# Six of eight kept stores issued by ScalarE, the first three sums made in pieces, and an earlier table load

## The diff under test

`keep` becomes a function of any engine. Of the eight kept blocks of an outer, GpSimd still stores A "21" and B "12" at product 4 of the outer before. The other six are issued by ScalarE after the `hi` pieces of products 0, 1 and 2 of the outer that uses them, each on semaphores of its own. Before, GpSimd issued "11" of both sides at product 3 of the outer before, and the rest from product 4 on to product 0. Loads wait for both sets of semaphores. In outer 0, S3 moves between the pieces of product 1, and T3, T2 and S2 are made in four pieces each, for which ScalarE waits one by one. Negations for outer 1 come half a product later in one more case. The bias loads move from ahead of ScalarE's first activation to after product 0, and the warm-up has 14 matmuls.

```diff
-WARM_UP = 20
+WARM_UP = 14
+KEPT_WITH = {0: [(0, "11"), (1, "11")], 1: [(0, "12"), (1, "21")], 2: [(1, "22"), (0, "22")]}
 NEG_ORDER = sorted((... NEG_AT[side, b][1]
-                    + (u == 1 and 2 < NEG_AT[side, b][1] < 7), ...
+                    + (u == 1 and NEG_AT[side, b][1] < 7), ...
+        def keep(eng, u, side, b):
+            if u >= OUTERS or not is_kept(u, side):
+                return
+            name = OUTER[u % len(OUTER)][side]
+            wait_loaded(eng, side, u, b)
+            eng.dma_start(source(u, side, name, b), slot(side, u, b)).then_inc(kept[by_scalar(side, b)][side][SLOT[side][u][b]], 16)
@@ gpsimd
                 if pos == 3:
                     add_term(v, 1, "22")
-                    keep(v, 0, "11")
-                    keep(v, 1, "11")
                 if pos == 4:
-                    keep(v, 1, "12")
-                    keep(v, 0, "21")
+                    keep(pool, v, 1, "12")
+                    keep(pool, v, 0, "21")
                     add_term(v, 0, "12")
                 if pos == 5:
                     add_term(v, 1, "21")
                     add_term(v, 0, "22")
-                    keep(v, 1, "22")
-                if pos == 6:
-                    keep(v, 0, "12")
-                if pos == 0 and u > 0:
-                    keep(u, 1, "21")
-                    keep(u, 0, "22")
@@ scalar, make_hi (the same for w with first_t2)
                 if q == 0 and k < KT - 1:
                     act.wait_ge(piece_loaded[0][k], 16)
-                elif q == 0 or k == 0:
+                elif q == 2 and k < KT - 1:
+                    act.wait_ge(first_s2, k + 1)
+                elif q in (0, 2) or k == 0:
                     wait_operand_a(u, pos)
@@ scalar
-            act.dma_start(b_enc_cols[:, :], b_enc[:, :]).then_inc(biases_loaded, 16)
-            act.dma_start(b_dec_cols[:, :], b_dec[:, :]).then_inc(biases_loaded, 16)
             for step in range(STEPS):
                 ...
+                if step < PRODUCTS:
+                    u, pos = divmod(step, POSITIONS)
+                    for side, b in KEPT_WITH.get(pos, []):
+                        keep(act, u, side, b)
+                if step == 0:
+                    act.dma_start(b_enc_cols[:, :], b_enc[:, :]).then_inc(biases_loaded, 16)
+                    act.dma_start(b_dec_cols[:, :], b_dec[:, :]).then_inc(biases_loaded, 16)
-                if step == 1:
+                if step == 4:
                     act.wait_ge(biases_loaded, 32)
@@ vector
+            def first_sums(k):
+                cols = slice(k * N, (k + 1) * N)
+                ...
+                dve.tensor_tensor(b12, b22, b12, ALU.subtract).then_inc(done, 1)
+                dve.wait_ge(done, made)
+                dve.tensor_tensor(b11, b12, b11, ALU.add).then_inc(w_summed if k == KT - 1 else first_t2, 1)
+                if k == 0:
+                    wait_loaded(dve, 0, 0, "22")
+                dve.tensor_tensor(a21, a22, g, ALU.subtract).then_inc(a_summed if k == KT - 1 else first_s2, 1)
@@ vector, program
+                        if k == 1 and step == 1:
+                            s3(u)
                     if step == 1:
-                        s3(u)
-                        t3(u)
-                        t2(u)
-                        s2(u)
+                        for k in range(KT):
+                            first_sums(k)
```

More of the change, by code:

```diff
@@ L133, with by_scalar @@
 BLOCKS = [A_BLOCKS, W_BLOCKS]
+def by_scalar(side, b):
+    return int(any((side, b) in blocks for blocks in KEPT_WITH.values()))
 def counts():
@@ L139, in counts @@
     for side, slots in ((0, A_SLOTS), (1, W_SLOTS)):
-        loads, adds, keeps = [0] * slots, [0] * slots, [0] * slots
+        loads, adds, keeps = [0] * slots, [0] * slots, [[0] * slots for _ in range(2)]
         for u in range(OUTERS):
@@ L148, in counts @@
                 terms[side, u, b] = adds[s]
-                kept_before[side, u, b] = keeps[s]
-                keeps[s] += 16 * is_kept(u, side)
-                kept[side, u, b] = keeps[s]
+                kept_before[side, u, b] = [keeps[by][s] for by in range(2)]
+                by = by_scalar(side, b)
+                keeps[by][s] += 16 * is_kept(u, side)
+                kept[side, u, b] = keeps[by][s]
     return first, terms_before, terms, kept, kept_before
@@ L159 @@
           (0, "12"): (-1, 8), (1, "21"): (-1, 9), (0, "22"): (-1, 10)}
-NEG_ORDER = sorted(((u + NEG_AT[side, b][0]) * 2 * POSITIONS + NEG_AT[side, b][1] + (u == 1 and 2 < NEG_AT[side, b][1] < 7), list(NEG_AT).index((side, b)), u, side, b)
+NEG_ORDER = sorted(((u + NEG_AT[side, b][0]) * 2 * POSITIONS + NEG_AT[side, b][1] + (u == 1 and NEG_AT[side, b][1] < 7), list(NEG_AT).index((side, b)), u, side, b)
                    for u in range(OUTERS) for side, b in NEG_AT if recipe(u, side)[1][1])
@@ L280, in build @@
         term_added = [[sem(f"a_term_added{i}") for i in range(A_SLOTS)], [sem(f"w_term_added{i}") for i in range(W_SLOTS)]]
-        kept = [[sem(f"a_kept{i}") for i in range(A_SLOTS)], [sem(f"w_kept{i}") for i in range(W_SLOTS)]]
+        kept_by_pool = [[sem(f"a_kept_by_pool{i}") for i in range(A_SLOTS)], [sem(f"w_kept_by_pool{i}") for i in range(W_SLOTS)]]
+        kept_by_act = [[sem(f"a_kept_by_act{i}") for i in range(A_SLOTS)], [sem(f"w_kept_by_act{i}") for i in range(W_SLOTS)]]
+        kept = [kept_by_pool, kept_by_act]
         stored = [{s: sem(f"stored{b}_{s}") for s in SUBS} for b in range(2)]
@@ L298, in build @@
         finished = sem("finished")
+        first_t3 = sem("first_t3")
+        first_t2 = sem("first_t2")
+        first_s2 = sem("first_s2")
         tail_loaded = sem("tail_loaded")
@@ L332, in wait_stored @@
                 eng.wait_ge(final_stored[b][s], final)
+        def keep(eng, u, side, b):
[4 more added lines that the diff above has]
+            eng.dma_start(source(u, side, name, b), slot(side, u, b)).then_inc(kept[by_scalar(side, b)][side][SLOT[side][u][b]], 16)
         def wait_kept(eng, side, u, b):
             if is_kept(u, side):
-                eng.wait_ge(kept[side][SLOT[side][u][b]], KEPT[side, u, b])
+                eng.wait_ge(kept[by_scalar(side, b)][side][SLOT[side][u][b]], KEPT[side, u, b])
         def of_outer(u, o):
@@ L400, in load @@
                 wait_source(sp, u, side, term, b)
-                if KEPT_BEFORE[side, u, b]:
-                    sp.wait_ge(kept[side][s], KEPT_BEFORE[side, u, b])
+                for by in range(2):
+                    if KEPT_BEFORE[side, u, b][by]:
+                        sp.wait_ge(kept[by][side][s], KEPT_BEFORE[side, u, b][by])
                 sp.dma_start(raw[side][:, s, :], source(u, side, term, b)).then_inc(loaded[side][s], 16)
@@ L466, in add_term @@
                 pool.dma_start(raw[side][:, s, :], source(u, side, term, b), accum_op=ALU.add).then_inc(term_added[side][s], 16)
[L468 to L473, removed]
             def add_spilled(u, s):
@@ L554, in make_hi @@
                     act.wait_ge(piece_loaded[1][k], 16)
-                elif q == 0 or k == 0:
+                elif q == 2 and k < KT - 1:
+                    act.wait_ge(first_t2, k + 1)
+                elif q in (0, 2) or k == 0:
                     wait_operand_w(u, pos)
@@ L676, in t1 @@
                 dve.tensor_tensor(b11, b22, b11, ALU.subtract).then_inc(w_summed, 1)
+            def first_sums(k):
+                cols = slice(k * N, (k + 1) * N)
+                a22, a21, g = slot(0, 0, "22")[:, cols], slot(0, 0, "21")[:, cols], raw[0][:, A_SLOT[0]["G"], cols]
+                b11, b12, b22 = slot(1, 0, "11")[:, cols], slot(1, 0, "12")[:, cols], slot(1, 0, "22")[:, cols]
+                if k == 0:
+                    wait_loaded(dve, 1, 0, "12")
+                    wait_loaded(dve, 1, 0, "22")
+                    dve.wait_ge(w_split, pieces(0, 0))
+                    dve.wait_ge(a_summed, S3)
+                done, made = (w_summed, T3) if k == KT - 1 else (first_t3, k + 1)
+                dve.tensor_tensor(b12, b22, b12, ALU.subtract).then_inc(done, 1)
+                dve.wait_ge(done, made)
+                dve.tensor_tensor(b11, b12, b11, ALU.add).then_inc(w_summed if k == KT - 1 else first_t2, 1)
+                if k == 0:
+                    wait_loaded(dve, 0, 0, "22")
+                dve.tensor_tensor(a21, a22, g, ALU.subtract).then_inc(a_summed if k == KT - 1 else first_s2, 1)
             def first_sum(u, pos):
```

## The program it belongs to

```python
# x: 2048 x 2 x 1024, W_enc: 2 x 1024 x 4096, W_dec: 2 x 4096 x 1024
f = relu(einsum('bld,ldf->bf', x, W_enc) + b_enc)   # 2048 x 4096
x_hat = einsum('bf,lfd->bld', f, W_dec) + b_dec     # 2048 x 2 x 1024
```

## The kernel as it stood

| what | value |
|---|---|
| time, median of 3 runs (lowest to highest) | 2160.58 us (2159.19 to 2161.3) |
| the profiled execution's own time / its span | 2158.68 us / 2156.5 us |
| TensorE busy | 2143.2 us (99%), 9428 matmuls, 20 of them warm-up |
| VectorE / ScalarE / GpSimd busy | 1837.5 (85%) / 1207.5 (56%) / 174.5 us (8%) |
| one inner product on TensorE, start to start, where nothing waits | 10.88 us |
| 1 MB stores of kept T blocks (`w_sum<-w_raw`), GpSimd's queue | x32, median 21.3 us from issue to landing |
| 1 MB loads of the same from DRAM (`w_raw<-w_sum`), SyncE's queue | x32, median 12.0 us |
| DMA engines busy from 8 us to 107 us | all of the time (share 1.01 to 1.04) |
| DMA moved by the software queue / the hardware queues | 233.85 MB for 45.8% / 294.14 MB for 34.6% of 16 engines' span |

### Profiler output for the unedited kernel

The page is one execution under the profiler, slowest core; times in us unless marked ns, Lnnn a source line. Parts: engine busy times, 40 slices in busy tenths (PEclk is TensorE's granted clock), DMA queues, the critical chain, the costliest instruction groups (busy, mean ns, idle before and its releaser), DMA issues.

```text
span 2156.5 us, 25168 instructions
## 1 busy us (share of the span) xinstructions
PE 2143.2 (99%) x9428; PEld 1771.7 (82%) x9428; DVE 1837.5 (85%) x2124; ACT 1207.5 (56%) x1893; POOL 174.5 (8%) x227
## 2 busy tenths in 40 slices
PE   9999999999999999999999999999999999999999
PEld 7788888888888888888887888888888888788887
DVE  7689889988877998898887899889888878888987
ACT  6655565555855456555594555556547555445543
POOL 0101001100000000000010010010001001101100
PEclk9999999999999999999999999999999999999999
DMA  9959988996954857764699699796949979999773
GB/s 333 325 195 274 339 261 225 300 341 163 331 208 178 270 175 235 176 214 164 205 305 342 241 313 311 248 221 201 261 164 273 305 199 289 319 265 224 220 161 78
DMA packets 74423, 531.19 MB, mean 246 GB/s; under 512 B 8512, under 2 KB 8512, under 8 KB 10048
## 3 DMA queue, kind: packets, MB, share of 16 engines
q0 software_dynamic: 32112, 233.85, 45.8%
q1 hardware_dynamic: 41040, 294.14, 34.6%
q10 hardware_dynamic: 1152, 1.60, 0.2%
HBM read 370.17 MB, written 159.38 MB: 246 GB/s over the span
## 4 chain that ended last, share of the span: by engine, by line
PE 88%; DMA 8%; DVE 2%; issue 2%; ACT 1%; SPq 0%; POOL 0%; POOLq 0%; DVEq 0%
PE ps L771 66%; PE ps L786 7%; PE ps L785 7%; PE ps L787 7%; DMA a_raw<-f_raw 5%; DMA a_raw<-xT 3%; DVE a_lo L621 0%; DVE w_lo L623 0%; DVE quarter L722 0%; ACT a_raw L590 0%; DVE w_raw L671 0%; SPq L403 0%; DVE a_raw L749 0%; DVE a_raw L650 0%; DVE w_raw L676 0%
## 5 line engine op out<-in xcount | busy, mean ns | idle before, releaser
L552 ACT ACTIVATE a_hi<-a_raw 128x512 fp32r<-128x512 f32 x784 | 493.0, 629 | 808.1 <-PE ps L771 515.1
L621 DVE TENSOR_TENSOR a_lo<-a_raw,a_hi 128x512 fp32r<-128x512 f32 x784 | 543.0, 693 | 283.0 <-ACT a_hi L552 282.7
L771 PE MATMUL ps<-a_lo,w_hi 128*128 128x512 f32 x2352 | 629.4, 389 | 5.4 <-DVE a_lo L621 5.4
L771 PE MATMUL ps<-a_hi,w_hi 128*128 128x512 f32 x2352 | 629.4, 389 | 1.9 <-ACT a_hi L552 1.8
L771 PE MATMUL ps<-a_hi,w_lo 128*128 128x512 f32 x2352 | 629.5, 389 | 0.0
L623 DVE TENSOR_TENSOR w_lo<-w_raw,w_hi 128x512 fp32r<-128x512 f32 x784 | 541.6, 691 | 14.3 <-ACT w_hi L557 13.4
L557 ACT ACTIVATE w_hi<-w_raw 128x512 fp32r<-128x512 f32 x784 | 484.3, 618 | 110.2 <-DVE w_raw L676 57.0
L771 PEld LDWEIGHTS ps<-a_lo,w_hi 128*128 128x128 f32 x2352 | 441.1, 188 | 98.5 <-DVE a_lo L621 7.3
L771 PEld LDWEIGHTS ps<-a_hi,w_hi 128*128 128x128 f32 x2352 | 441.3, 188 | 94.8 <-ACT a_hi L552 2.2
L771 PEld LDWEIGHTS ps<-a_hi,w_lo 128*128 128x128 f32 x2352 | 442.0, 188 | 91.9
L722 DVE TENSOR_TENSOR quarter<-ps,quarter 128x1024 f32<-128x1024 f32 x326 | 383.9, 1223 | 0.0
(11 more groups left out here) (27 smaller groups left out, 685.1 us busy)
## 6 DMA issues: line engine op xcount, KB each, us to landing
w_raw<-w_dec SPq DMA_DIRECT2D x40, 1024.0 KB, 12.1
w_raw<-w_enc SPq DMA_DIRECT2D x39, 1024.0 KB, 12.9
w_raw<-w_enc POOLq DMA_DIRECT2D x32, 1024.0 KB, 12.7
w_sum<-w_raw POOLq DMA_DIRECT2D x32, 1024.0 KB, 21.3
w_raw<-w_sum SPq DMA_DIRECT2D x32, 1024.0 KB, 12.0
f_raw<-quarter SPq DMA_DIRECT2D x32, 1024.0 KB, 15.1
a_raw<-f_raw SPq DMA_DIRECT2D x32, 1024.0 KB, 11.7
a_raw<-f_raw POOLq DMA_DIRECT2D x32, 1024.0 KB, 15.5
```

The costliest lines, as they stand in the source:

```text
L552: act.activation(a_hi[:, r, :], slot(0, u, A_OF[pos])[:, cols], ACT.Copy).then_inc(a_hi_made, 1)
L621: dve.tensor_tensor(a_lo[:, r, :], slot(0, u, A_OF[pos])[:, cols], a_hi[:, r, :].bitcast(f32), ALU.subtract).then_inc(a_split, 1)
L771: last = pe.matmul(bank, b[:, r, w], a[:, r, :], start=FRESH_BANK[q % POSITIONS] and term == 0 and k == 0, stop=False, skip_group_check=True)
```

## Measured

Run time stayed within half a per cent, up by 0.29%.

| | before | after |
|---|---|---|
| time, median of 17 runs each (lowest to highest) | 2160.42 us (2158.2 to 2162.51) | 2166.07 us (2162.65 to 2170.7) |
| the profiled execution's own time / its span | 2158.68 / 2156.5 us | 2163.82 / 2162.0 us |
| GpSimd's software queue | 233.85 MB, 45.8% | 183.51 MB, 40.0% |
| ScalarE's hardware queue | 1.60 MB, 0.2% | 51.93 MB, 5.8% |
| stores of kept T blocks, issue to landing, median | 21.3 us (x32) | 9.4 us (x24, ScalarE's), 16.3 us (x8, GpSimd's) |

The ratio is 1.0029, with a 95% interval of 1.0022 to 1.0037: 5.65 us slower, where 4.8 us faster was forecast. The time lies outside the range.

The account below looks back on a forecast made before the run. TensorE is busy for 99% of the span, so only its start and few idle gaps can give time. The sum was 2160.6 - 5.5 - 0.8 + 1.5 = 2155.8 us, range 2152.5 to 2161.5 us.

Parts of the forecast that it names:

- Gain from the three gaps behind S2: TensorE's three gaps ended by VectorE's remainders after S2 all close, as A "22" loads sooner: -5.5 us.
- Gain at the start: Earlier ScalarE table load and six fewer warm-up matmuls start TensorE near 6.2 instead of 8.1 us; mostly lost again: -0.8 us.
- The price: B "11" is stored one product before T2 overwrites it; new gaps on the eight outers with kept T: +1.5 us.
- The way to the other side: Late stores in all eight outers hold T2 up about 1.5 us each, ending near 2166 us; slower by over 0.2%: chance 0.13.

## Afterwards

### Why the prediction was wrong

**The main cause of the 5.65 us.** The change issues the store of kept B "22" at product 2 of the outer that uses it. Where the outer holds T2, the next one loads that same block again, to make T4 from it. That load waits for the store, and ScalarE's negation of the block, at the end of product 3, waits for the load. ScalarE works in program order, so the rounding of product 4's operands stands behind it and TensorE idles. ScalarE's waits for such loads grew from 0.3 to 28.0 us, and TensorE gained gaps of 1.6, 2.0 and 2.4 us, the last two with a halved clock behind them (granted clock 0.50). With that negation alone moved one product later, every store left in place, the kernel took 2154.88 us, 11.2 us less than the change. With that one store given back to GpSimd it took 2156.96 us, 9.1 us less. The third gap, in outer 24, has a second part: there SyncE's loads also wait for the late store of B "11", and then go out together. With B "22" alone given back, ScalarE still waited 13.7 us in that outer, and TensorE lost 2.3 us there against the kernel before, where the whole change lost 4.0.

**Gain from the three gaps behind S2, forecast 5.5 us.** The forecast was that without the kept "11" stores ahead of it in GpSimd's queue, the accumulating load of A "22" lands in time for S2. That mechanism was right. In outer 1 that load took 22.2 us to landing instead of 30.6; the waits ahead of S2 fell from 14.3 to 2.7 us, and all three gaps closed, as they did with the old start and only the stores moved. The size was too small: the profile gives 1.85, 1.81 and 3.60 us, 7.3 in all, since the third gap had been followed by a halved clock, which the term left out. The 1.85 us of outer 1 is not the stores' alone: with the new start and every store left with GpSimd, TensorE came later and that gap closed too.

**Gain at the start, forecast 0.8 us.** TensorE did begin sooner, but the gain was gone by product 2. The forecast took six warm-up matmuls at 0.34 us each off 8.1 us, for a start near 6.2 us; it was 7.2. The fourteen that were left took 5.9 us, 0.42 us each:

```profile
1.46 5.92 PE L825 MATMUL ps<-warm 128*128 128x512 f32 x14 [1.46 <-DVE warm L758]
7.22 1.09 PE L805 MATMUL ps<-a_hi,w_hi 128*128 128x512 f32 x4
```

The 0.34 us was a mean of two paces. In the profile before, the warm-up matmuls start 0.43 us apart up to 5.5 us and 0.23 us apart from 5.8 us on, so the change cut six of the fast kind. After, the fast pace came only at 6.7 us. The rows give a granted clock of 1.00 for both paces, so what sets them is not shown here. A still shorter warm-up would have gained little: in the run with the new start and the old stores the warm-up ended sooner, and TensorE then waited 0.3 us for the first rounding of W and began at 6.9 us.

When product 2 can begin is set by VectorE's first three sums. They ran from 23.88 to 32.7 us instead of 23.63 to 30.5: each A piece stands between two of the other sums, and the first waited 1.0 us for A "22". The twelve pieces took 8.8 us, where the forecast had 7.4. TensorE idled 3.3 us instead of 1.8, with a halved clock behind it (0.52 between 34 and 36 us). Nor is the old start as good as the profile of before shows: in the two other kernels with it TensorE idled 2.4 and 2.7 us at this place, each time with a halved clock behind. In times, the new start with all stores left to GpSimd made 2159.9 us against 2160.0 before.

**The price, forecast 1.5 us.** This is the step that failed. The forecast put down 1.5 us for late stores and looked for them in one place, where VectorE's sum T2 overwrites B "11", and took all eight outers with kept T blocks as alike. That wait came (8.8 us on VectorE in four places, where the stores took 13 to 17 us to land, near the estimate of 12 to 16), and no gap of TensorE stands behind it. What the sum lacked is the other reader of a kept block, the load for the next outer, and the engine that waits for that load. The price was 9 to 11 us by the two runs above and 9.5 us in the profile (1.69, 3.79 and 4.02), and it fell on three of the four outers with T2 as their operand. The way to the other side that the prediction named, near 2166 us, gave about the right time by the wrong mechanism, T2's wait in all eight.

The Trainium skill, "DMA: Bandwidth & Descriptors", section "Issuing engines are not separate DMA queues", says that DMAs of all issuing engines run on the same 16 DMA engines and interleave. The traces agree: from 60 to 110 us, where the DMA engines were busy all of the time in both kernels (share 1.02), they moved 334 GB/s before and 337 after. The stores themselves landed sooner, in 9.4 us at the median from ScalarE's queue where they had taken 21.3 us from GpSimd's. That this is the waiting behind GpSimd's other transfers fits the traces, but no run tests it alone.

**What stays open.** Whether the pieces help or hurt is not settled: with the old stores the profile with whole sums is 1.7 us better at product 2, and the medians lie 1.1 us the other way. The part of B "11" in outer 24 is read from the trace of the run with B "22" given back; no run moved the store of B "11" by itself.

### What to carry to other kernels

When a store is moved later, list all that waits for it: the overwrite of its buffer, and every load that reads the stored data again, then the in-order engine that stands in front of that load. Here the second chain cost 9 to 11 us, and one change in ScalarE's program order took it away. The engine that issues the loads is in order too, so one late store holds up the loads behind it, and they then go out together. And where an engine is 99% busy, price a gap by the matmuls lost around it, not by its idle time alone.

### What the runs showed of the hardware

A gap costs more than its idle time where the granted clock falls behind it. After the gap of 2.4 us in the kernel before the clock read 0.51, that is the 1.2 GHz level, and closing the gap gave 3.6 us. After the change's gap of 2.0 us near 1353 us it read 0.50, and the gap cost 3.8 us. Behind the gap of 1.6 us near 285 us the clock stayed at 1.00 (2.4 GHz), and it cost 1.7 us. The length of the gap alone does not decide it. In the run with the new start and the old stores TensorE idled 2.7 us at the place of the first of these gaps, and the clock stayed at 1.00:

```profile
1862.00:1864.00 2.00, 0.60 (x3) 0.52 (x4) 2.00 (x4) 0.63 (x1) 0.36 (x1) 1.00 0.97 410
1864.00:1866.00 2.00, 2.00 (x10) 1.55 (x9) 2.00 (x3) 0.00 (x0) 0.00 (x0) 1.00 1.05 442
```

The Trainium skill, "TensorE: Matmul & The Clock Gate", section "What's actually happening", calls the throttled level the default that activity releases. The windows agree: TensorE had been idle just before each fall and was busy when the clock came back.

The start differs between executions by about 2 us: in the three kernels with the old start, whose first products have the same instructions, product 2 lay at 0, 1.68 and 2.28 us against the profile of before. One profile is not enough to price a microsecond there.
